# An embedding, attention and mixture-of-experts kernel: attention ordered tile by tile, the first expert per tile in plain fp32, the second expert product with rows on partitions

### What does this kernel compute?

```python
h = tok(weight, x, end_ids)                    # scan from the right over each sequence
h = h + attn(layernorm(h))                     # 8 heads of 16; scores -(q - k)**2 / 4
z = layernorm(h); n = layernorm(z) * ln_g + ln_b
logits = n @ w_r.T + b_r                       # 8 experts
gates = softmax(top_k(logits, 2))
hid = gelu(n @ W1[e] + b1[e])                  # 128 -> 512, each expert e
stack[e] = hid @ W2[e] + b2[e]                 # 512 -> 128
h = h + z + sum over the top two of gates * stack
```

### What was edited?

The order of the three units on PE, DVE and ACT in attention is rewritten: weighted products of tile 0 stand among the scores, shifts among the minima, and the first tile's chain among the shifts of the third. `u_h0` is made by POOL. Statistics are read from PSUM directly; the copy `h1` follows them. In `output` the residual's matmul comes first.

Expert 0 is worked tile by tile, with plain fp32 matmuls on `w1_f` and `hn_t` (`first_up`, `first_down`, `first_gelu`), among the tile chains. W1 is split for experts 1 to 7 only. Gelu's table is loaded behind the last exponential of attention.

The second product has the hidden tile stationary and W2 moving: per tile four matmuls of 128 columns, rows on partitions, in four rotating banks. The gate is then a value per partition: `weigh` and `weigh_bias` add to `acc` in place, which `base_rows` fills first. The gates come from Tanh of half the difference of the two logits. Turned gates, broadcasts, POOL's sum and the last combining on PE are gone. b2 is loaded to all partitions.

```diff
@@ sp @@
+            sp.dma_start(b2_rows[:].rearrange("p e d -> p (e d)"), b2.to_broadcast([P, E * D])).then_inc(b2_in, 16)
             sp.wait_ge(clsrow_ready, 1)
@@ pool @@
             weigh_values(1)
+            pool.wait_ge(base_coef, 1)
+            for i in range(NT):
+                G.tensor_scalar(u_h0[:, i], h0[:, i], base_scale[:, i:i + 1], base_shift[:, i:i + 1], ALU.mult,
+                                ALU.add).then_inc(u_ready, 1)
-            for e in range(E):
+            for e in range(1, 6):
                 low_w1(e)
             for i in range(NT):
                 roots(i)
-            for e in range(E - 2):
-                sum_up(e)
+            for e in range(6, E):
+                low_w1(e)
@@ act @@
+            for n in range(0, 3):
+                squares(n)
             spread_near(0)
+            for n in range(3, 6):
+                squares(n)
+            exps(0, 0)
+            for n in range(6, 9):
+                squares(n)
+            exps(0, 1)
             spread_near(1)
             for n in range(9, 12):
                 squares(n)
+            exps(0, 2)
+            spread_near(2)
             exps(0, 3)
...
+            turn_heads(0)
             exps(2, 0)
             exps(2, 1)
             exps(2, 2)
+            take_residual(0)
             exps(2, 3)
+            nc.scalar.activation(warm2[:], iota_part[:], ACT.Gelu)
+            def first_gelu(i, f):
+                act.wait_ge(first_done, i + 1)
+                nc.scalar.activation(hid[:, 0, f, tile(i)], ps[:, FIRST_BANKS[i], f * P:(f + 1) * P], ACT.Gelu,
+                                     bias=b1_col[:, 0, f:f + 1]).then_inc(first_ready, 1)
+            take_rows(0)
+            turn_heads(1)
+            turn_heads(2)
+            take_residual(1)
+            first_gelu(0, 0)
+            take_rows(1)
+            first_gelu(0, 1)
+            take_residual(2)
+            first_gelu(0, 2)
+            first_gelu(0, 3)
+            first_gelu(1, 0)
+            take_rows(2)
...
+                    if n == 1:
+                        act.wait_ge(gap_ready, 1)
+                        nc.scalar.activation(pair_tanh[:], pair_gap[:], ACT.Tanh).then_inc(tanh_ready, 1)
@@ dve @@
+            closest_keys(1, 0)
+            closest_keys(1, 1)
+            shift(0, 0)
+            closest_keys(1, 2)
+            closest_keys(1, 3)
+            shift(0, 1)
+            closest_keys(2, 0)
+            closest_keys(2, 1)
+            shift(0, 2)
+            closest_keys(2, 2)
+            closest_keys(2, 3)
+            shift(0, 3)
+            shift(1, 0)
+            shift(1, 1)
             normalise_heads(0)
+            shift(1, 2)
+            shift(1, 3)
+            shift(2, 0)
+            shift(2, 1)
             residual(0)
+            shift(2, 2)
             normalise_heads(1)
+            shift(2, 3)
             double_norm(0)
             normalise_heads(2)
             residual(1)
             double_norm(1)
             residual(2)
+            split_rows(0)
+            double_norm(2)
...
+            def weigh_bias(e, i):
+                dve.wait_ge(acc_step, bias_step(e, i) - NT)
+                V.scalar_tensor_tensor(out=acc[:, i], in0=b2_rows[:, e], scalar=gate[:, i, e:e + 1], in1=acc[:, i],
+                                       op0=ALU.mult, op1=ALU.add).then_inc(acc_step, 1)
+            def weigh(e, i):
+                dve.wait_ge(down_done, e * NT + i + 1)
+                dve.wait_ge(acc_step, weigh_step(e, i) - NT)
+                V.scalar_tensor_tensor(out=acc[:, i], in0=ps[:, down_bank(e, i), 0:D], scalar=gate[:, i, e:e + 1],
+                                       in1=acc[:, i], op0=ALU.mult, op1=ALU.add).then_inc(acc_step, 1)
+            def make_table(i):
+                dve.wait_ge(acc_step, weigh_step(E - 1, i))
+                V.tensor_copy(tab[:, i, 0], acc[:, i]).then_inc(table_ready, 1)
+                dve.wait_ge(table_ready, 2 * i + 1)
+                V.tensor_tensor(tab[:, i, 1], acc[:, i], tab[:, i, 0].bitcast(F32), ALU.subtract).then_inc(table_ready, 1)
...
+            base_rows(1)
             base_rows(2)
             class_ids()
+            for e in range(E - 1):
+                for i in range(NT):
+                    weigh(e, i)
+                for i in range(NT):
+                    weigh_bias(e, i)
+                one_hot(e)
+            for i in range(NT):
+                weigh_bias(E - 1, i)
             one_hot(HOT_STEPS - 1)
+            for i in range(NT):
+                weigh(E - 1, i)
+                make_table(i)
@@ pe @@
+            direct(0)
+            turned(0)
+            direct(1)
+            direct(2)
+            turned(1)
+            direct(3)
+            for n in range(2, 4):
                 turned(n)
+            direct(4)
+            turned(4)
+            direct(5)
+            turned(5)
             turn_near(0)
+            direct(6)
+            turned(6)
+            direct(7)
+            turned(7)
+            turned(8)
+            weighted(0, 0)
+            direct(8)
+            turned(9)
+            direct(9)
+            turned(10)
+            turned(11)
+            weighted(0, 1)
+            direct(10)
+            direct(11)
+            weighted(0, 2)
             turn_near(1)
+            weighted(0, 3)
             turn_near(2)
...
             weighted(2, 2)
+            turn_rows(0)
+            weighted(2, 3)
+            def first_up(i, f):
+                if f == 0:
+                    pe.wait_ge(hnt_ready, i + 1)
+                    if i == 0:
+                        pe.wait_ge(w1_in[0], 16)
+                        pe.wait_ge(shift_ready, UNITS)
+                    if i == 2:
+                        pe.wait_ge(heads_ready, heads_parts(1))
+                mm = M(ps[:, FIRST_BANKS[i], f * P:(f + 1) * P], w1_f[:, 0, f * P:(f + 1) * P], hn_t[:, tile(i)],
+                       start=True, stop=True)
+                if f == FT - 1:
+                    mm.then_inc(first_done, 1)
+            def first_down(i):
+                if i == 0:
+                    pe.wait_ge(w2_in[0], 32)
+                    pe.wait_ge(heads_ready, heads_parts(2))
+                else:
+                    pe.wait_ge(logit_read, i + 1)
+                for f in range(FT):
+                    pe.wait_ge(first_ready, FT * i + f + 1)
+                    mm = M(ps[:, FIRST_DOWN[i], 0:D], hid[:, 0, f, tile(i)], w2_f[:, 0, f], start=(f == 0), stop=(f == FT - 1))
+                mm.then_inc(down_done, 1)
             turn_back(1)
+            turn_back(2)
             output(1)
+            first_up(0, 0)
+            first_up(0, 1)
             output(2)
+            first_up(0, 2)
+            first_up(0, 3)
             route(0)
             turn_rows(1)
             route(1)
+            for f in range(FT):
+                first_up(1, f)
+            turn_rows(2)
+            first_down(0)
+            route(2)
+            for f in range(FT):
+                first_up(2, f)
+            first_down(1)
...
+            def down(e, i):
+                m = (e - 1) * NT + i
+                if i == 0:
+                    pe.wait_ge(w2_in[e // 2], 32)
+                    pe.wait_ge(gelu_ready, FT * e)
+                if m >= 4:
+                    pe.wait_ge(acc_step, weigh_step(1 + (m - 4) // NT, (m - 4) % NT))
+                elif m == 0:
+                    pe.wait_ge(first_ready, NT * FT)
+                    pe.wait_ge(acc_step, weigh_step(0, NT - 1))
+                for f in range(FT):
+                    mm = M(ps[:, down_bank(e, i), 0:D], hid[:, e % 2, f, tile(i)], w2_f[:, e, f], start=(f == 0), stop=(f == FT - 1))
+                mm.then_inc(down_done, 1)
             for e in range(1, E):
                 for f in range(FT):
                     up(e, f).then_inc(up_done, 1)
+                for i in range(NT):
+                    if e > 1:
+                        down(e - 1, i)
+                    elif i == NT - 1:
+                        first_down(i)
+            for i in range(NT):
+                down(E - 1, i)
...
-                pe.wait_ge(table_ready, 2 if g < 7 else 4)
+                pe.wait_ge(table_ready, 4 if g < 4 else 6)
```

More of the change, by code:

```diff
@@ L56, with build @@
 UNITS = NT * PAIRS
-GR = LOW + E
 HT = 2 * B
-def build(nc, x, weight, end_ids, columns, wv, wm, b_r, w1, ffn_columns, w2, out):
+def build(nc, x, weight, end_ids, columns, wv, wm, b_r, w1, ffn_columns, b2, w2, out):
     ctx = ExitStack()
@@ L184, in build @@
         rank = sb("rank", [P, NT, E])
[L185 to L198, removed]
+        pair_half = sb("pair_half", [P, NT, E])
+        pair_logit = sb("pair_logit", [P, NT, E])
+        pair_sum = sb("pair_sum", [P, NT, 1])
+        pair_gap = sb("pair_gap", [P, NT, E])
+        pair_tanh = sb("pair_tanh", [P, NT, E])
+        gate = sb("gate", [P, NT, E])
+        acc = sb("acc", [P, NT, D])
         tab = sb("tab", [P, NT, 2, D], F32R)
```

(48 more changed lines are left out.)

263 lines of the change are left out of this document (65 added, 198 removed).

### What did one profiled run look like?

One profiled execution on the slowest core, in us unless ns is written; L12 is line 12 of the kernel. 1 busy time (PEld: TensorE's weight loads), 2 busy tenths in 40 slices (PEclk: granted clock), 3 DMA queues, 4 the chain that ended last, 5 costly groups with the idle time before them and its releaser, 6 DMA issues.

```text
span 101.0 us, 1448 instructions
## 1 busy us (share of the span) xinstructions
PE 84.8 (84%) x437; PEld 68.0 (67%) x437; DVE 57.8 (57%) x174; ACT 54.9 (54%) x120; POOL 31.3 (31%) x65
## 2 busy tenths in 40 slices
PE   0065899997998972879999999999999999989940
PEld 0043469665998951857788777777777776779930
DVE  1599999889795664559345050413223138269970
ACT  0746397999987132019725566565646463128850
POOL 6832230399996412400000032505050514000000
PEclk9999999999999999555589999999999999999999
DMA  0589999274000000000000000000000000003774
GB/s 5 61 286 403 334 290 290 59 256 162 10 0 0 0 0 0 0 0 0 6 0 0 0 0 0 0 0 0 0 0 0 6 0 0 0 3 114 301 298 118
DMA packets 8167, 7.59 MB, mean 75 GB/s; under 512 B 1440, under 2 KB 6240, under 8 KB 8032
## 3 DMA queue, kind: packets, MB, share of 16 engines
q1 hardware_dynamic: 7440, 7.41, 23.6%
q10 hardware_dynamic: 720, 0.10, 0.6%
HBM read 5.40 MB, written 2.11 MB: 74 GB/s over the span
## 4 chain that ended last, share of the span: by engine, by line
PE 61%; DVE 16%; ACT 13%; DMA 3%; issue 3%; POOL 1%; DVEq 0%
PE ps L1220 21%; PE ps L1305 7%; PE ps L1209 6%; PE ps L1210 6%; PE ps L1211 6%; ACT prob L544 4%; PE ps L1139 3%; DMA ends_i<-in_end_ids 3%; DVE prob L847 2%; DVE prob L725 2%; ACT prob L555 2%; PE ps L1074 2%; PE ps L1232 1%; ACT hn_t L567 1%; ACT L642 1%
## 5 line engine op out<-in xcount | busy, mean ns | idle before, releaser
L661 ACT ACTIVATE w_f<-ps,ffn_cols 128x384 f32<-128x384 f32 x32 | 18.2, 580 | 16.0 <-PE ps L1211 15.9
L1220 PE MATMUL ps<-w_f 128*128 128x384 f32 x64 | 26.0, 496 | 0.0
L1209 PE MATMUL ps<-hn_hi,w_hi 128*128 128x384 f32 (+2 forms) x35 | 21.6, 616 | 1.4 <-DVE hn_lo L885 1.2
L510 POOL TENSOR_TENSOR acc<-acc,term 128x384 f32<-128x384 f32 x6 | 8.7, 1442 | 34.4 <-DVE term L970 34.4
L970 DVE SCALAR_TENSOR_TENSOR term<-ps,ffn_cols,gate_bc 128x384 f32<-128x384 f32 (+2 forms) x9 | 5.1, 571 | 22.9 <-PE ps L1220 15.9
L1210 PE MATMUL ps<-hn_lo,w_hi 128*128 128x384 f32 (+2 forms) x35 | 12.8, 365 | 0.0
L1211 PE MATMUL ps<-hn_hi,w_lo 128*128 128x384 f32 (+2 forms) x35 | 12.6, 361 | 0.0
L1220 PEld LDWEIGHTS ps<-w_f 128*128 128x128 f32 x64 | 11.9, 193 | 0.9
L1209 PEld LDWEIGHTS ps<-hn_hi,w_hi 128*128 128x128 f32 x35 | 7.8, 222 | 5.8 <-DVE hn_lo L885 1.3
L1210 PEld LDWEIGHTS ps<-hn_lo,w_hi 128*128 128x128 f32 x35 | 7.9, 227 | 3.8 <-issue 0.3
L458 POOL TENSOR_TENSOR w_lo<-w_f,w_hi 128x512 fp32r<-128x512 f32 x8 | 10.0, 1289 | 0.0
(11 more groups left out here) (185 smaller groups left out, 132.2 us busy)
## 6 DMA issues: line engine op xcount, KB each, us to landing
w_f<-in_w SPq DMA_DIRECT2D x4, 512.0 KB, 6.8
w_f<-in_w SPq DMA_DIRECT2D x8, 256.0 KB, 6.9
out_y<-w_f SPq DMA_DIRECT2D x6, 256.0 KB, 2.6
cls_all<-cls_dram SPq DMA_DIRECT2D x1, 1024.0 KB, 4.8
out_y<-w_f SPq DMA_DIRECT2D x4, 128.0 KB, 2.3
wm_sb<-in_wm ACTq DMA_DIRECT2D x1, 64.0 KB, 2.4
emb<-in_weight SPq DMA_DIRECT2D x1, 32.0 KB, 2.8
ffn_cols<-in_ffn_columns ACTq DMA_DIRECT2D x1, 24.0 KB, 5.3
```

What stands on the lines that cost most here:

```text
L510: G.tensor_tensor(acc[:], acc[:], term[:, e % 2], ALU.add).then_inc(acc_ready, 1)
L661: nc.scalar.activation(hid[:, e % 2, f], ps[:, n % 4, 0:ROWS], ACT.Gelu, bias=b1_col[:, e, f:f + 1]).then_inc(gelu_ready, 1)
L1209: M(dst, w1_hi[:, e, c], hn_hi[:, rows], start=True, stop=False)
L1220: M(ps[:, 4 + e % 2, 0:ROWS], w2_f[:, e, f], hid[:, e % 2, f], start=(f == 0), stop=(f == FT - 1)).then_inc(down_done, 1)
```

### What were the times without the change?

| | |
|---|---|
| median of 3 runs (all) | 102.84 us (102.8, 102.84, 103.25) |
| profiled execution | 103.02 us |
| its span, first to last instruction | 101.0 us |
| mean granted TensorE clock | 0.949 |
| busy: PE, DVE, ACT, POOL | 84.8, 57.8, 54.9, 31.3 us |

### What was expected?

TensorE bounds the expert loop, VectorE attention, with a serial stretch between. Loop start 44.7, loop 34.5, tail 2.9 and look-up to end 11.46 sum to 93.6 span; 95.6 profiled, 95.4 us forecast; own range 94.0 to 97, whole 94.0 to 99.2.

### Faster or slower?

New time over old: 0.9498, so faster.

| | before | after |
|---|---|---|
| median of 4 runs | 102.94 us (102.8 to 103.25) | 98.58 us (97.39 to 99.38) |
| profiled execution, its span | 103.02, 101.0 | 98.92, 97.2 |
| expert 1's first product | 48.01 | 47.55 |
| end of the last second product | 87.14 | 81.91 |
| start of the look-up | 89.54 | 84.36 |

The ratio is 0.9498, with a 95% interval of 0.9418 to 0.9579: faster. The forecast was 95.4 us, the range 94.0 to 99.2. In this run and the next, executions with a mean granted TensorE clock of 1.00 took 97.0 to 97.5 us, those with about 0.982 took 98.2 to 99.4; the one profiled here had 0.982.

What follows compares the result with a forecast made beforehand.

Steps and rivals of the forecast that it cites:

- The loop: From expert 1's first product to the last second product: 34.5 us, 4.6 less than before, at 4.8 per expert.
- Rival 4: Expert loop: the turned second product's weight loads are not hidden; 114.7 us if all bare, 105 if half; chance 0.04.
- Rival 3: Gates: Tanh is not in Gelu's table, so extra table loads cost about 1.3 us; time 96.7; chance 0.08.
- The loop's start: Expert 1's first product, after attention and the tile chains: at 44.7, 3.3 us earlier; bounds 43.5 and 46.
- so a new order can't shorten it by much: Attention: VectorE's same 12 minima and 12 shifts fill 12.3 of 13.9 us; last shift forecast at about 34.6.
- this sign of being wrong: End of attention: the first tile's rows later than 36 would mean PE's order costs more than allowed; forecast 34.9.
- the term from these rows to the loop: Before the loop: from the third tile's rows at 41.4, through PE's queue at full clock, to 44.7.
- That one expert's split of W1 goes takes work off ScalarE and POOL beside the key chain: Before the loop: one W1 split fewer on ScalarE and POOL, costed at nothing because the key chain doesn't wait for it.
- The table load: Gelu's load behind the last exponential holds ScalarE until 36.5, delaying heads 1 and eating a saved wait of 0.27.
- The tail: Last product to look-up: VectorE's remaining work takes 2.9 us, 0.5 later than before; bounds 2.0 and 3.4.
- Rival 1: Before the loop: the clock falls, making 44.7 about 49 and costing another microsecond in the loop; 97 to 100.7; chance 0.23.
- Rival 2: Tail: the clock falls while PE idles 2.9 us, slowing the look-up by 1.8, twice at most; 97.2 to 99; chance 0.20.

Runs made afterwards that it cites:

- the next: The changed kernel run once more, nothing altered, for its spread and as the base of variants: 97.86 us, median of 6; ratio 0.9481.
- the one such place that was tried: Against the changed kernel, the second turn of minima goes ahead of tile 0's third weighted product on TensorE: 97.59 us; ratio 0.9466.

### Why was the prediction right, and where it was off?

- *The loop.* Right: 34.36 for 34.5, experts 4.76 apart for 4.8, a wait of 0.1 at expert 1's second product for none. Rival 4 fell: the 168 loads cost nothing that shows. The sentence of the Trainium skill, "TensorE: Matmul & The Clock Gate", section "Part 3: Packing small matmuls — row/col tiling", that a weight load overlaps a running matmul only where it goes to other rows of the array is not borne out here: 19.5 us of full-height loads lie beside 19.8 us of matmuls. Rival 3 fell too: one table load for Gelu, and Tanh in 0.22.
- *The loop's start, 44.7 forecast, 47.55 measured.* This is the step that failed, in two terms. First the third tile's rows (their end), 42.62 for 41.4; 1.06 of it is there in the first tile's rows already, 35.96 for 34.9. That VectorE has the same 12 minima and 12 shifts, "so a new order can't shorten it by much", was right and answered the wrong question; the new order lengthened it. The forecast put the last shift at 34.6 and it ended at 35.71; VectorE waited 3.5 us in sum between its first minimum and its last shift (0.28, 0.40, 0.69, 0.36, 0.92, 0.81), against 0.41 to 1.17 in the three profiled executions with the former order. The mechanism, TensorE's queue with weighted products that wait for exponentials, was named (tile 1's first shift at 27.8, and it came at 28.77), but the one such place that was tried gave 0.27, so how much of the loss is this mechanism is not shown. Part of the cost was hidden in the baseline too, since the other parts alone would have brought the first tile's rows to 33.4, not the 34.5 that I compared with. The upper bound of 36 for these rows, "one exponential more", held (35.96), and so this sign of being wrong stayed silent on a loss of 2.5 to 3 us. In the second profiled execution the rows of both tiles come 0.56 earlier, so some of the 1.22 is the execution's.
- Second, the term from these rows to the loop: 3.3 forecast, 4.93 measured (42.62 to 47.55). Of it, 1.28 are POOL's two subtractions. "That one expert's split of W1 goes takes work off ScalarE and POOL beside the key chain" looked at what left and not at what was moved: two splits now stand behind the roots, beside VectorE's splitting. The profile of before had a row for it: a one-hot of 1499 ns where 743 is usual, beside POOL's sum of 1.44 us from 83.01 on. The other 0.35 is TensorE's queue, which was taken to have the first products of tiles 0 and 1 in its idle time: without POOL's part, 3.99 less 0.35 for the rows themselves is 3.64, and there, in the run with all splits ahead of the roots, the third tile's turn starts at 42.60, behind tile 1's first product (41.60, 0.99), 0.56 after the rows.
- *The table load.* The forecast had it hold up heads 1. It did, but moving it won 0.2, because the copy of `h` is wanted at the same time. In the former order it is not on the chain.
- *The tail.* 2.45 for 2.9: three bias rows and a one-hot pass 0.1 to 0.2 faster in a row than I took.
- *The clock.* Rival 1 didn't come: it stayed at 1.00 from 32 to 82 us. Rival 2 did, as described, in six of ten executions: 8.94 for 7.51 is 1.43, where 1.8 was put. It is not the forecast's main case that the median shows, but the failed start of the loop and rival 2 mixed.
- *The range.* That 98.58 lies in 94.0 to 99.2 is in part luck. The loop's start lies outside its own bounds of 43.5 to 46, and even the executions at full clock (97.03 to 97.53) lie above 97, the end of the forecast's own range; the room up to 99.2 had been given for rivals 1 and 2, not for attention and POOL.
- *The sum.* 2.85 at the loop's start, -0.14 in the loop, -0.45 in the tail's order, 1.38 behind: 3.64, against 97.2 less 93.6. Faster was right, since the loop's gain (39.13 to 34.36) is larger than all of these.

Open: how the 3 us of the attention order divide among its waits. One was taken out and gave back 0.27. Of the rest, up to 0.5 goes with the early scores (below), by the two figures 2.5 and 3; it was not measured by itself.

### What carries over to other kernels?

A reordering is priced by the waits it creates in every queue it touches, not by the operations it leaves the same: take each engine's new queue and ask, for each instruction, who stands behind it. Work that is "off the path" on GpSimd is placed by what VectorE does beside it. And whatever leaves TensorE's tail is replaced by nothing: here a serial stretch of 2.45 us on VectorE cost its own time and, in about half of the executions, the clock of what followed.

### What did the runs show of the hardware?

- While POOL subtracts 128x512 tiles (1.25 us each), VectorE's cast of 128x128 in SBUF took 1.31 (0.22 else), its subtraction 1.26 (0.29), a `tensor_scalar` 1.42 (0.35), three bias rows 2.92 (0.87); a logit (0.15, at 39.98 in the run with the former order of attention), and the minima and shifts of attention beside five more such subtractions (0.51 and 0.54 each from 23 to 27.6), all of which read PSUM, were not stretched. The Trainium skill, "SBUF — State Buffer", section "Who interferes with whom", says that GpSimd and VectorE share a pair of SBUF ports, that a VectorE operation with two SBUF inputs or in a mode that uses both ports needs it, and that the later one waits until the other's whole instruction is over. The trace agrees: each such operation ends 0.1 to 0.15 us behind a subtraction of POOL.
- The same 2.45 us without a matmul cost the clock in some executions and not in others.
- Early scores of 384 columns follow each other in 0.32 us and later ones in 0.17, while the record says clock 1.00 throughout. 0.32 is also what a first product of 384 columns took in the kernel before at a granted clock of 0.51; its line in the chain stands below. So the early scores run at the pace of the lower clock, though the record does not say it. The change came at about 22 us in the first profiled execution of the changed kernel and at 21 in the second; over the nine profiled executions with the new order of attention it came between 20.5 and beyond 23, and in the three with the former order (the kernel before is one of them) at about 18, 20 and 20. It differs between executions of one kernel; whether the order moves it too is open, and so is its cause.

```profile
48.67 0.32 PE ps L1210
```
